# A four-layer gated cross-attention kernel on one core: expert products in steps, weight packs behind the tokens, eight banks in one store

### Which function is being tuned?

```python
# x, ctx: (8, 256, 128); one layer norm ahead of each sublayer
x = x + tanh(g_xattn[0]) * L0_xattn(layernorm(x), ctx)   # 16 heads, adj + mask
x = x + tanh(g_ffn[0])   * L0_ffn(layernorm(x))          # 1 of 8 experts, 128 -> 128
x = x + tanh(g_xattn[1]) * L1_xattn(layernorm(x), ctx)   # 16 heads, rope, causal
x = x + tanh(g_ffn[1])   * L1_ffn(layernorm(x))          # LoRA, top 2 of 8, 128 -> 512 -> 128
x = x + tanh(g_xattn[2]) * L2_xattn(layernorm(x), ctx)   # 4 heads, 1 kv head
x = x + tanh(g_ffn[2])   * L2_ffn(layernorm(x))          # 1 of 8 experts, 128 -> 512 -> 128
x = x + tanh(g_xattn[3]) * L3_xattn(layernorm(x), ctx)   # 16 heads
x = x + tanh(g_ffn[3])   * L3_ffn(layernorm(x))          # the first two rows only

def L0_ffn(x):
    idx = argmax(x @ sign(tile_sigs).T)
    return (einsum("bsd,tde->bste", x, W) + b)[idx]      # the chosen expert
def L2_ffn(x):
    idx = argmax(softmax(x @ Wr.T))
    inter = sum_e (idx == e) * gelu(x @ W1[e] + b1[e])
    return layernorm(inter @ Wo + bo + x) * gamma + beta
```

### What does the change do?

The layer-2 expert product `inner` (four groups of 128 hidden columns) becomes three steps named `expand` and a last `inner`; the layer-0 product `outer` becomes `fore` and `outer`, one for each half of the tokens. The weight packs' transfer (`consts`) is placed after the context loads of all four first rows and the token fetches of rows 0 and 1. The bank `pv`, which held the weighed values alone, joins the store, which has eight banks instead of seven. The eight leads have other values.

```diff
@@ -41,7 +41,7 @@
 SUBLAYERS = 8
 TAIL_ROWS = 2
 GROUP = 8
-STACKS, WIDES, PROBS, BANKS = 3, 2, 4, 7
+STACKS, WIDES, PROBS, BANKS = 3, 2, 4, 8
 COLS = 32
 LANES = P // COLS
 SETS = HEADS // LANES
@@ -119,7 +119,8 @@
             out += k[0] + [("stats", 4 + l, row)] + k[1] + [("norm", 4 + l, row), ("plus", 4 + l, row), ("flip", 4 + l, row)] + k[2]
             out += [("route", l, row)] + ([("gate", l, row)] if l == 1 else []) + k[3] + [("choose", l, row)] + k[4]
             out += [("spread", l, row)]
-            out += [[], [("inner", l, row), ("again", l, row)], [("inner", l, row), ("lift", l, row)]][l]
+            out += [[], [("inner", l, row), ("again", l, row)], [("expand", l, row, i) for i in range(FT - 1)] + [("inner", l, row), ("lift", l, row)]][l]
+            out += [("fore", l, row)] if l == 0 else []
             out += [("outer", l, row)] + ([("finish", l, row)] if l == 2 else [])
     if row < TAIL_ROWS:
         out += [("stats", 7, row), ("norm", 7, row), ("plus", 7, row), ("flip", 7, row)] + [("deep", 3, row, i) for i in range(2)] + [("deep_out", 3, row)]
@@ -127,7 +128,7 @@
 
 
 AHEAD = 2
-LEAD = [280.3, 290.2, 324.8, 314.7, 4.7, -4.1, 22.7, 13.6]
+LEAD = [278.1, 297.8, 281.0, 302.6, -18.0, 11.8, -8.3, 1.7]
 
 
 COST = {"load": [("SP", .4), ("PE", .4), ("ACT", .27), ("DVE", 1.55), ("POOL", .7)], "mask": [("SP", .4)], "fetch": [("SP", .8)], "consts": [("SP", 3)],
@@ -153,9 +154,9 @@
         "route": [("PE", .55), ("DVE", 1.67)], ("route", 1): [("PE", .45), ("DVE", .5), ("ACT", .15)], "gate": [("DVE", 2.6)],
         "choose": [("PE", .35), ("ACT", .27)], ("choose", 1): [("PE", .55), ("ACT", .55)],
         "spread": [("PE", 1.2), ("DVE", 2.27)], ("spread", 1): [("PE", .35), ("DVE", .6)],
-        "inner": [("PE", 15.2), ("ACT", 3.5)], ("inner", 1): [("PE", 3.5), ("ACT", 1.44)],
+        "expand": [("PE", 3.9)], "fore": [("PE", 2.15)], "inner": [("PE", 3.9), ("ACT", .95)], ("inner", 1): [("PE", 3.5), ("ACT", 1.44)],
         "again": [("PE", 1.75), ("ACT", 1.44), ("POOL", 2.35)], "lift": [("POOL", .7)],
-        "outer": [("PE", 4.2), ("DVE", .5)], ("outer", 1): [("PE", 1.8), ("DVE", 1.1)],
+        "outer": [("PE", 2.15), ("DVE", .5)], ("outer", 1): [("PE", 1.8), ("DVE", 1.1)],
         ("outer", 2): [("PE", 1.85), ("DVE", 1.63), ("POOL", .7)], "finish": [("DVE", 1.56)],
         "deep": [("PE", 1.65), ("ACT", 2.2)], "deep_out": [("PE", 3.6), ("DVE", .6)], "store": [("SP", .1)]}
 PLACING = 0.45
@@ -192,9 +193,11 @@
             out.append((s, first))
     elif i:
         out.append((s, own[i - 1]))
+    if kind == "consts":
+        out += [(("load", 0, r), "SP") for r in range(ROWS)] + [(("fetch", 0, r), "SP") for r in range(2)]
     if kind == "fold":
         out.append((("consts", 0, ROWS - 1), "SP"))
-    if l >= 1 or kind in ("attend", "o_flip", "route", "choose", "spread", "outer"):
+    if l >= 1 or kind in ("attend", "o_flip", "route", "choose", "spread", "fore", "outer"):
         if eng != "SP":
             out.append((("fold", 0, 0), eng))
     if kind == "attend" and eng in ("ACT", "DVE"):
@@ -214,7 +217,7 @@
                 "route": [(of("flip", 4 + l), "ACT")],
                 "choose": [(of("gate" if l == 1 else "route", l), "DVE")],
                 "spread": [(of("choose", l), "ACT")],
-                "inner": [(of("spread", l), "DVE")], "again": [(of("inner", l), "ACT")],
+                "inner": [(of("spread", l), "DVE")], "expand": [(of("spread", l), "DVE")], "fore": [(of("spread", l), "DVE")], "again": [(of("inner", l), "ACT")],
                 "outer": [(of(*[("spread", 0), ("again", 1), ("inner", 2), ("", 0)][min(l, 3)]), ["DVE", "POOL", "ACT", ""][min(l, 3)])],
                 "deep": [(of("flip", 7), "ACT")],
                 "deep_out": [(of("deep", 3, 1), "ACT")]}.get(kind, [])
@@ -248,10 +251,16 @@
     out = []
     if eng == "PE":
         out += [(use, ring, until) for use, ring, until in psum_uses(s)]
+        if kind == "expand" and s[3] == 0:
+            out.append(("h0_ps", "two", ("h0", l, row)))
+        if kind == "fore":
+            out.append(("f_ps", "one", ("x_fed", l, row)))
     if kind == "attend" and eng == ("DVE" if l == 0 else "ACT"):
         out.append(("probs_in", "probs", ("weighed", l, row, s[3] // 2)))
     if kind == "attend" and eng == "PE" and s[3] == 0:
         out.append(("turn", "turn", ("sums", l, row)))
+    if kind == "weigh" and s[3] == 0:
+        out.append(("pv_ps", "one", ("sums", l, row)))
     if (kind, eng) == ("mask", "SP"):
         out.append(("mask", "wide", ("biasT_ps", 0, row)))
     if (kind, l, eng) in (("spread", 0, "DVE"), ("spread", 2, "DVE"), ("inner", 1, "ACT")):
@@ -284,8 +293,8 @@
         "choose": [("onehotT_ps", "one", "onehotT")] + ([("u_ps", "one", "u")] if l == 1 else []),
         "spread": [("pick_ps", "one", "picked")] if l == 1 else
                   [("spread0_ps", "two", "spread0"), ("spread1_ps", "two", "spread1")],
-        "inner": [("h0_ps", "two", "h1" if l == 1 else "h0")],
-        "outer": [("f_ps", "one", "f_in" if l else "x_fed")],
+        "inner": [("h0_ps", "two", "h1")] if l == 1 else [],
+        "outer": [("f_ps", "one", "f_in")] if l else [],
         "deep": [("t_ps", "two", "ht")],
         "deep_out": [("f_ps", "one", "x_fed")],
     }
@@ -298,6 +307,8 @@
     wide = l != 2
     if eng == "PE":
         own = [use for use, _, _ in psum_uses(s)]
+        if kind in ("inner", "outer") and not own:
+            own = ["h0_ps" if kind == "inner" else "f_ps"]
         return own + {"again": ["h1_ps"], "weigh": ["weighed"]}.get(kind, [])
     if eng == "DVE":
         return {"split": [], "fold": ["folded_dve"], "load": ["ctx_var"],
@@ -580,7 +591,6 @@
         small, rest = (t[0:3 * E, :, :].rearrange("p r n -> p (r n)") for t in (probs[2], probs[1]))
 
         banks = ctx.enter_context(nc.psum_tensor("banks", [P, BANKS * 512], F32))
-        pv = ctx.enter_context(nc.psum_tensor("pv", [P, 512], F32))
 
 
         const_in = ctx.enter_context(nc.semaphore("const_in"))
@@ -944,6 +954,7 @@
                                            scale=1.0 if l == 2 else HD ** -0.5).then_inc(sem["probs"], 1)
                     if kind == "divide":
                         act.wait_ge(sem["weighed"], at("weighed", ("weigh", l, row, SETS - 1 if l != 2 else 0)))
+                        pv = bank("pv_ps", ("weigh", l, row, 0))
                         act.activation(weighed_sb[b][:, :, :], pv[:, :].rearrange("p (g q) -> p g q", g=2), ACT.Copy).then_inc(sem["sums"], 1)
                     if kind == "route" and l == 1:
                         act.wait_ge(sem["gate_in"], at("gate_in", s))
@@ -967,7 +978,7 @@
                         ins.then_inc(sem[f"h{i}"], 1)
                     if kind == "inner" and l == 2:
                         act.wait_ge(sem["h0_ps"], at("h0_ps", s))
-                        act.activation(h[:, 0, :, :], bank("h0_ps", s)[:, :].rearrange("p (f q) -> p f q", f=FT), ACT.Gelu).then_inc(sem["h0"], 1)
+                        act.activation(h[:, 0, :, :], bank("h0_ps", ("expand", l, row, 0))[:, :].rearrange("p (f q) -> p f q", f=FT), ACT.Gelu).then_inc(sem["h0"], 1)
                     if kind == "deep":
                         i, first = s[3], ("deep", 3, row, 0)
                         if i == 0:
@@ -1131,9 +1142,8 @@
                                 pe.wait_ge(sem["v"], at("v", ("kv", l, row)))
                             else:
                                 pe.wait_ge(sem["v_placed"], at("v_placed", ("attend", l, row, 0)))
-                            ended = turn_before(l, row)
-                            if ended:
-                                pe.wait_ge(sem[ended[0]], plan.value[ended])
+                            claim(pe, "pv_ps", s)
+                        pv = bank("pv_ps", ("weigh", l, row, 0))
                         g, j = part // 2, part % 2
                         both = [("attend", l, row, 2 * part + i) for i in range(2)]
                         ready = "masked" if l == 1 else "probs"
@@ -1206,7 +1216,7 @@
                                              selb[:, (4 * i + e) * P:(4 * i + e + 1) * P], ohT[b][0:E, :])
                                 ins.then_inc(sem[f"spread{i}_ps"], 1)
                     r = ("spread", l, row)
-                    if kind in ("inner", "again"):
+                    if kind in ("expand", "inner", "again"):
                         if l == 1:
                             i = 0 if kind == "inner" else 1
                             if i == 0:
@@ -1222,24 +1232,28 @@
                                 ins = mm(dst, W("loraB")[:, ft * P:(ft + 1) * P], um[b][:, i, :], start=False, stop=True, skip_group_check=True)
                             ins.then_inc(sem[f"h{i}_ps"], 1)
                         if l == 2:
-                            pe.wait_ge(sem["spread1"], at("spread1", r))
-                            claim(pe, "h0_ps", s)
-                            for ft in range(FT):
```

(35 more changed lines are left out.)

### What does the profiler show before the change?

One profiled execution on the slowest core, in us unless ns is written; L12 is line 12 of the kernel. 1 busy time (PEld: TensorE's weight loads), 2 busy tenths in 40 slices (PEclk: granted clock), 3 DMA queues, 4 the chain that ended last, 5 costly groups with the idle time before them and its releaser, 6 DMA issues.

```text
span 1066.7 us, 19274 instructions
## 1 busy us (share of the span) xinstructions
PE 880.5 (83%) x7316; PEld 573.0 (54%) x7316; DVE 787.8 (74%) x1849; ACT 493.7 (46%) x753; POOL 302.4 (28%) x324
## 2 busy tenths in 40 slices
PE   1778787788899998887898877787888999998686
PEld 1533346454566676663465323564456667776443
DVE  3899998778666945449778999878779574554783
ACT  2655453345534532217874656234554343322475
POOL 3600246443443211100323023655335330110000
PEclk9999777698989999988999989677998999988899
DMA  9100000000000000000110000000000000000000
GB/s 322 33 2 2 2 1 1 1 2 2 2 1 2 2 1 6 6 1 2 42 32 21 2 2 1 1 1 2 3 3 1 1 2 1 1 1 1 2 7 17
DMA packets 11741, 14.26 MB, mean 13 GB/s; under 512 B 1604, under 2 KB 10716, under 8 KB 11396
## 3 DMA queue, kind: packets, MB, share of 16 engines
q1 hardware_dynamic: 11552, 12.88, 3.7%
q10 hardware_dynamic: 100, 0.14, 0.1%
HBM read 11.55 MB, written 1.05 MB: 12 GB/s over the span
## 4 chain that ended last, share of the span: by engine, by line
PE 43%; DVE 40%; ACT 7%; issue 6%; SPq 1%; DMA 1%; POOL 1%; DVEq 0%; ACTq 0%
PE banks L986 36%; DVE nm_row L1440 13%; DVE probs L1459 5%; PE pv L986 4%; ACT probs L943 2%; DVE qf_row L1470 2%; DVE wide L1529 2%; DVE st_row L1283 2%; PE banks L682 2%; DVE xn_row L1395 1%; DVE mv_row L1285 1%; DMA xn_row<-in_ctx 1%; ACT wide L965 1%; ACT qT_row L860 1%; ACT kT_row L860 1%
## 5 line engine op out<-in xcount | busy, mean ns | idle before, releaser
L1440 DVE TENSOR_REDUCE nm_row<-banks 128x4 f32<-128x1024 f32 (+1 forms) x192 | 210.3, 1128 | 39.2 <-PE banks L986 38.6
L776 POOL TENSOR_TENSOR rstd_row<-rstd_row,neghalf 128x2 f32<-128x2 f32 x66 | 47.6, 721 | 365.8 <-DVE rstd_row L1390 277.8
L943 ACT ACTIVATE probs<-banks 128x1024 f32<-128x1024 f32 (+1 forms) x144 | 128.2, 933 | 36.5 <-PE banks L986 35.9
L986 PE MATMUL banks<-wide,c 128*128 128x256 f32 x512 | 127.9, 406 | 0.0
L986 PE MATMUL banks<-qT_row,kT_row 50*128 50x256 bf16 (+2 forms) x896 | 89.9, 298 | 29.6 <-DVE nm_row L1440 15.6
L986 PE MATMUL pv<-probs,vpad 128*32 128x256 f32 (+1 forms) x1536 | 105.7, 395 | 9.8 <-ACT probs L938 6.6
L986 PE MATMUL banks<-kT_row,qT_row 48*128 48x256 bf16 (+2 forms) x896 | 92.3, 294 | 25.7 <-DVE nm_row L1440 15.7
L986 PEld LDWEIGHTS banks<-wide,c 128*128 128x128 f32 x512 | 101.0, 202 | 18.3 <-issue 0.9
L938 ACT ACTIVATE probs<-probs 128x1024 f32<-128x1024 f32 x64 | 67.5, 1056 | 50.0 <-DVE probs L1459 48.1
L986 PE MATMUL banks<-c,wide 128*128 128x128 f32 x512 | 85.4, 336 | 3.7 <-POOL wide L834 3.7
L986 PEld LDWEIGHTS banks<-c,wide 128*128 128x128 f32 x512 | 79.6, 245 | 8.1 <-issue 6.4
(11 more groups left out here) (220 smaller groups left out, 1585.5 us busy)
## 6 DMA issues: line engine op xcount, KB each, us to landing
c<-in_c SPq DMA_DIRECT2D x1, 2500.0 KB
wide<-in_mask SPq DMA_DIRECT2D x8, 256.0 KB, 2.9
qT_row<-mT_row SPq DMA_DIRECT2D x96, 4.0 KB
c<-in_c SPq DMA_DIRECT2D x1, 1194.5 KB
xn_row<-in_ctx SPq DMA_DIRECT2D x8, 128.0 KB, 3.5
x_row<-in_x SPq DMA_DIRECT2D x8, 128.0 KB, 2.4
late<-in_late SPq DMA_DIRECT2D x2, 512.0 KB, 15.4
out<-x_row SPq DMA_DIRECT2D x8, 128.0 KB, 2.0
```

Source lines behind the costliest of these rows:

```text
L776: return pool.tensor_tensor(t, t, neghalf[:, 0:n], ALU.pow)
L943: act.activation(dst[:, :, 0:w], src[:, :, 0:w], ACT.Exp, scale=1.0 if l == 2 else HD ** -0.5).then_inc(sem["probs"], 1)
L986: return pe.matmul(dst, lhsT, rhs, start=start, stop=stop, **kw)
L1440: V.tensor_reduce(nm[b][:, t, :, 2 * jp:2 * jp + 2], ps[:, :, :, 0:kn], AX.X, ALU.max, negate=True).then_inc(sem["max"], 1)
```

### What were the times without the change?

| | |
|---|---|
| median of 3 runs | 1077.46 us (1068.86 to 1085.23) |
| profiled execution: time, span | 1068.41 us, 1066.7 us |
| granted TensorE clock, mean | 0.902 |
| TensorE busy | 880.5 us, 83% of the span |
| TensorE weight loads (overlap the products) | 573.0 us, 54% |
| VectorE busy | 787.8 us, 74% |
| ScalarE busy | 493.7 us, 46% |
| GpSimd busy | 302.4 us, 28% |
| chain that ended last | TensorE 43%, VectorE 40%, ScalarE 7%, issue 6% |

### What was expected?

The prediction took the kernel to be bound, where the change acts, by TensorE and by what its order makes VectorE wait for; 1077.5 - 8 - 10 = 1059 us, forecast as 1058, range 1032 to 1082.

### Faster or slower?

Change in run time: -3.0%.

The changed kernel takes 1044.39 us (median of four runs, 1036.78 to 1046.37) where the kernel before takes 1079.77 us beside it: ratio 0.9696, 95% interval 0.9656 to 0.9737, so 33 us or 3.0% faster by the ratio (the two medians differ by 35 us). The forecast was 1058 us.

What follows compares the result with a forecast made beforehand.

Steps and rivals of the forecast that it cites:

- the start: First context-row waits of TensorE, 21.1 us: moving the weight packs behind the rows' tokens was to save 8 us.
- the bank: Eighth bank in the common store: said to answer to no wait in the cited rows, 0 us.
- two other terms: The eighth bank in the common store and the sublayer-0 product in two steps, each put at 0 us.
- the layer-2 term: Sublayer 2's expert product, 16 us a block: in four steps another row's short product can go between; 10 us saved.
- The three kinds of wait: Three rows of VectorE's waits on TensorE, single waits 12.4, 14.3 and 14.7 us, adding to 119 us; 40 us removable.
- The layer-0 product in two steps: Sublayer-0 expert product split in two: said to answer to no wait in the cited rows, 0 us.
- The clock: A denser program may draw a lower clock, as in stretches at 0.76 and 0.88; this widened the range upwards.

### Why was the prediction right in direction, and too small?

**Main cause.** The kernel became 33 us faster mainly because the expert products no longer stand as long blocks in TensorE's program. With both products whole again and a plan fitted to that, the changed kernel takes 1064.3 us instead of 1044.4; in the structure of before, with the weight packs first and seven banks, putting them in steps takes 1084.4 us down to 1061.3. By the ratios that is 21 us both times. The layer-2 product alone made whole cost 11 us by the medians (1055.3 us, ratio 0.9822 with 0.9743 to 0.9902), the layer-0 product on top 9 us more; the intervals of these two overlap, so their shares are less sure than their sum.

**The forecast** took 8 us for the start and 10 us for the layer-2 product off 1077.5 us, which gives 1059.5, and named 1058 us; its largest chance, 0.49, was on a change within 2%, and that missed. The 33 us are made up otherwise than its sum: about 1.5 us from the start, 11 to 14 from the layer-2 product, some 9 from the layer-0 product, nothing seen from the bank, and about 12 from the plan. That the range held owes something to luck, since the start was counted too high and two other terms at nothing.

**The mechanism of the layer-2 term** was forecast rightly: VectorE waited up to 14.7 us for one TensorE product of about 15 us while another row's short step stood behind it. Put together in place in the same plan, the steps gave waits of up to 20.3 us and 1098.6 us. Transfers aside, VectorE's longest single wait is 9.6 to 10.5 us in each of the six kernels with steps, and 14.7 to 20.3 us in each of the five with the layer-2 product in one piece.

**Its size**, 10 us, lies close to the 11 us by the medians and 14 us by the ratios that the product alone was worth, but the two factors behind it did not come out. It took a third of 119 us of waits as removable, 40 us, and a quarter of that as reaching the end, "since TensorE and not VectorE limits those stretches". The three kinds of wait did fall by 50 us, to 69 us. But others grew: all of VectorE's waits on TensorE fell by 21 us, and its idle time by 24.9 us, for the change as a whole. So less could be removed, and more than a quarter of it reached the end; that the product of the two came out near is partly luck. The discount was wrong because VectorE's work done in those stretches is missing from the stages that follow. TensorE was limiting in the late window of each wave, at 83 and 89 us busy of 100, but VectorE is the busier engine later: before, 92.8 us of 100 from 600 to 700 us, and 36.5 of 40 from 1000 to 1040 us, where it is now 24.1. In the two late windows together VectorE did 107 us of work before the change, 136 us after it, 124 us with the layer-2 product whole again and 107 us with both whole. The Trainium skill, page "Perfetto Trace Analysis", section "Optimization Strategy", says that a kernel whose most-contended engine changes over time may gain from interleaving those regimes. The traces agree, with the 107 and 136 us just named.

**The layer-0 product in two steps** was put at 0 us, because no wait row named it. It was worth about 9 us (1064.3 against 1055.3 us, with intervals that overlap). A block need not show as a waiter's row of its own: waits are listed by who waits, and the same waiters can stand behind every block. This step of the prediction missed.

**The start** was put at 8 us. In the kernel before, the packs went ahead of the context of rows 1 and 0 (the prediction says 2 and 3, which went first there). The first 100 us did gain about that (TensorE busy 61.2 us with the packs first, 68.6 with them behind), but the end moved by only 1.5 us with all orders held (1045.9 against 1044.4 us). Four rows are in flight, and VectorE is busy 88.4 of the 100 us that follow (92.0 with the packs first), so it catches up in part there. This term missed too: an idle time at the start was taken at face value. A larger delay did reach the end: with the old leads the packs were issued at 29.6 us, VectorE idled for 13.2 us, and moving them up gave 10.3 us.

**The bank** was put at 0 us and nothing of it is seen: with it kept apart, seven banks in the store and a plan of its own, 1044.9 against 1044.4 us.

**The clock.** The prediction feared a lower clock in a denser program, and pointed at stretches of 0.76 and 0.88. Those rows say otherwise: the clock was 0.76 where TensorE was busy 78.8 us of 100, 0.88 at 83.2 us and 0.90 at 89.5 us, and in the changed kernel 0.81 at 75.6 us, 0.91 at 90.0 and 0.95 at 94.2. The mean granted clock went from 0.902 to 0.909 and TensorE's busy time from 880.5 to 876.9 us: nothing lost. The gain of the steps is not the clock's either: at a mean granted clock of 0.899, single executions took 1042.6 us changed and 1063.2 us with both products whole.

**What stays open.** Of the 33 us, 21 are the steps. The other 12 belong to the packs' place, the bank and the plan together, of which the new leads are a part: the changed kernel with the old leads takes 1067.5 us. These runs don't divide them further, since a new plan moves the time by itself. The structure of before with a newly fitted plan was 8 us slower than before although its planned sum was better. Two plans with steps and seven banks, of nearly equal sum (1005.7 us with the packs behind and 1003.4 us with them first), took 1044.9 and 1061.3 us; of these 16 us about 5 were lost up to 350 us, and the rest in the 30 us that follow, where twelve of TensorE's steps stood in another order and the granted clock was 0.68 instead of 0.94. The same chance is in the two estimates of the steps; that they agree at 21 us supports them but doesn't bound it.

### What carries over to other kernels?

Where several independent rows share in-order engines, look for the longest uninterruptible step of the busiest engine and compare it with the longest single waits of the other engines. Where they matched here, cutting the step cost no busy time, and work of the engine that limits the next stage was done earlier. Don't discount it because the cut engine is the busier one there; ask which engine limits the work that gets released. And when one part of a planned program is undone, hold the orders and move one thing, or count on a shift from the new plan alone: here 8 us of a thousand with the structure unchanged, and up to 16 us where one small thing was undone besides. If two plans differ by more than their sums say, compare the times of the same outputs first; that finds the stretch in which the time is lost.

### What did the runs show of the hardware that wasn't expected?

The granted clock shows its two levels in single products: the same layer-2 product instruction (128x256, f32) has a median of 379 ns and a longest of 796 ns before, and 379 and 795 ns after, a factor of 2.1, as between 2.4 and 1.2 GHz. Cutting the blocks left that median where it was; the group's busy time fell from 127.9 to 119.9 us, and its mean from 406 to 388 ns, so fewer of them ran at the lower level. TensorE's total keeps only 3.6 of these 8 us: other groups grew, such as the products with the probabilities, from 105.7 to 110.4 us.
